# An attention, routed-expert and ternary-FFN kernel: experts numbered the other way round, and another order of work in the last stage

## The chip, the cores and the metric

The kernel runs on one core of one Trainium2 chip. The metric is the device time of one execution in microseconds (us): here the median of three runs. Five engines work side by side, each through its own instructions in program order: TensorE (PE; PEld is its weight load), VectorE (DVE), ScalarE (ACT), GpSimd (POOL) and SyncE (SP), which here only issues transfers (DMAs). They wait for one another on semaphores.

## The reference, cut to what matters

32 sequences of 100 tokens with 256 features pass four residual blocks:

```python
x = x + tanh(g_xattn[0]) * xattn0(layernorm(x), ctx, ctx)        # softmax attention over 361 context rows
x = x + tanh(g_ffn[0])   * moe(layernorm(x))                     # 8 experts, below
x = x + tanh(g_xattn[1]) * ((layernorm(x) / 10) @ ((ctx / 10).T @ ctx))     # linear attention
x = x + tanh(g_ffn[1])   * bitffn(layernorm(x))                  # ternary weights, int8-like activations
# moe:
for i in range(8):
    wi = w_flat[:, i:i+1]                    # > 0 only for a token's two best experts
    h = relu((x_flat * wi) @ w1[i].T + b1[i])
    out = where(wi > 0, h @ w2[i].T + b2[i], out)
```

In `moe` a later expert overwrites an earlier one, so each token keeps only the **higher-numbered** of its two best experts. With this input the experts 0 to 7 keep 0, 64, 324, 393, 649, 862, 508 and 400 tokens. `bitffn` is: layer norm with gamma and beta, rounding to 8-bit steps by the row's largest value, a 256 to 1024 product, gelu, rounding again, a 1024 to 256 product.

## The kernel before

All tokens stay on the chip as 25 tiles of 128 tokens (`X`). Three stages follow one another.

**Stage 1** (first attention and the routing) ends with a plan: tokens are sorted by expert into slots of 128, each expert beginning a new slot. The eight counts above fill 0, 1, 3, 4, 6, 7, 4 and 4 slots: 29 of the 32 that the loop walks; the last three do nothing on PE.

**Stage 2** (`step2` on each engine) walks the slots in expert order. For each slot POOL gathers its tokens (L494), DVE normalises them (L1264), PE transposes them (L698), DVE copies the expert's first weight into a working place (two halves, L1271 and L1283), PE multiplies (L715), ACT takes the first half through relu (L923) and DVE the second (L1278), PE multiplies by the second weight (L737), DVE scales (L1291) and ACT's queue stores the result (L917). SP loads the weights: experts 0 and 1 during stage 1, the others in pairs, each pair only when the pair ahead has landed (L391 to L396); it signals a pair as a whole:

```python
            for e in range(2, E):
                load_w1(e)
                load_w2(e)
                if e % 2 == 1:
                    sp.wait_ge(expert_in[e // 2], 64)
                    sp.sem_inc(expert_ready, 2)
```

On DVE the wait for a slot's expert (L1269) stands in the same step ahead of L1278 of the slot before.

**Stage 3** (linear attention and the ternary FFN) is a software pipeline written out by hand: a loop over 37 steps on each engine, in which a piece of work for tile t stands in step t + lag (`tile_at(step, lag)`). Order within a step is the order in the code. What a tile goes through, with the short names used from here on:

- POOL: gather of its expert output (L526), **x2** adds it to X (L507, a sum of two 128x256 arrays), **rs3** (L530, L532) and **nb3** (L515) finish the norm; later **rs4** (L510, L512), **xb** (L520, also a sum of two 128x256 arrays), inv1 and inv2 (L504, L523).
- DVE: **bn3** (L1309, L1311); **x3** (L1335), **bn4** (L1341, L1343), **h0a** (L1353) and **h0b** (L1305) (the norm times gamma, then plus beta: each reads two arrays from SBUF, h0b after rs4), **amx**, q1, q2 (L1321, L1332, L1338); **hb** (L1328); **amh**, h1s, h2 (L1346, L1349, L1301); **out** (L1317).
- ACT: xn3 (L985), xn3T (L824), **xq** (L975), **xqT** (L990), **gelu** (L971), **hq** (L964), **hqT** (L980), and the copies of S and W below (L824).
- PE: **t31** (transposes of xn3, L698), **tB** (L798), **tq** (transposes of xq, L698), **f1** (first FFN product, L787), **th** (L804), **f2** (second FFN product, L818). Beside the tiles run 32 batches, each with **S** (L756) and **W** (L766): `batches(step, quarter)` puts them in one of four places of a step, by the batch's number; so a step holds two or three of them.
- SP: loads the context of batch b once W of batch b - 8 is done (L402), and behind it in the same queue stores finished tiles (L419), whose two buffers `out` needs back.

tq and t31 write one PSUM bank (0) that xqT and xn3T read; tB and f2 write another (3) that x3 and out read. f1 of a tile needs its xqT, f2 its hqT, hb its f1.

## Time and profile before

| | |
|---|---|
| median of 3 runs | 653.27 us (653.19 to 653.69) |
| the profiled execution | 648.28 us, its span 646.5 us, mean granted clock 0.944 |
| busy share of the span | PE 88%, PEld 78%, DVE 60%, ACT 42%, POOL 29% |
| stage 1, about | 0 to 188 us |
| stage 2, first slot's product to last | 194 to 419 us |
| stage 3, first t31 to the end | 443 to 646.5 us |

A row of a timeline is one instruction or a run of like ones: start, length, engine, line, what it does, and in brackets how long the engine had been idle and what ended that. The chain of waits follows the work that ended last back through what released it. Matmuls are pipelined, so the distance from one start to the next says what a matmul costs.

### The profile page before, as it was taken

To read this page: it belongs to the slowest core of one execution; us is meant where nothing else is said; L and a number is where in the kernel's file an instruction comes from. 1 tells how busy PE (TensorE), PEld (TensorE's weight loads), DVE (VectorE), ACT (ScalarE), POOL (GpSimd) and SP (SyncE) were. 2 spreads that over 40 slices of the span, in tenths; PEclk is the share of its full clock that TensorE was granted. 3 is DMA by queue.
4 is the path that set the end of the run, shared out by engine and by line. 5 is a ranking of instruction groups with operands and counts; after the bars stand their busy time and mean duration, and the time that the engine had idled before them with its cause. 6 is when DMAs were issued, how large, how long until landed. Compare 5 with 4: busy or idle time off the path is not lost.

```text
span 646.5 us, 13296 instructions
## 1 busy us (share of the span) xinstructions
PE 569.5 (88%) x4090; PEld 502.7 (78%) x4113; DVE 387.0 (60%) x1191; ACT 271.8 (42%) x674; POOL 189.2 (29%) x394
## 2 busy tenths in 40 slices
PE   8999999999343999999999999907899989989975
PEld 7888888888233999999999999806788878878853
DVE  3665655666662344445444454451688979979882
ACT  2435545544000111122112221122588878778863
POOL 2113101110111111121111111107776757665231
PEclk8999999999758899999999999966999999999986
DMA  8996688743208961111111111137855555640000
GB/s 317 397 388 238 226 270 296 217 160 90 76 24 303 355 229 33 39 34 41 33 33 41 35 38 33 33 128 282 326 170 152 174 178 176 184 145 17 18 24 25
DMA packets 28413, 96.57 MB, mean 149 GB/s; under 512 B 3834, under 2 KB 14753, under 8 KB 25425
## 3 DMA queue, kind: packets, MB, share of 16 engines
q1 hardware_dynamic: 19392, 82.85, 36.7%
q0 software_dynamic: 2864, 7.53, 4.2%
q10 hardware_dynamic: 6112, 5.63, 2.6%
q8 instruction: 24, 0.39, 0.3%
q14 instruction: 21, 0.16, 0.1%
HBM read 85.21 MB, written 10.79 MB: 148 GB/s over the span
## 4 chain that ended last, share of the span: by engine, by line
PE 76%; DMA 6%; ACT 6%; DVE 6%; issue 4%; POOL 1%; DVEq 1%; SPq 0%; PEldq 0%; ACTq 0%; POOLq 0%
PE PS L715 16%; PE PS L737 16%; PE PS L624 7%; PE PS L604 6%; PE PS L756 5%; PE PS L766 4%; PE PS L595 4%; PE PS L635 4%; PE PS L818 3%; PE PS L787 3%; ACT W2A L980 3%; PE PS L698 2%; DMA out<-W2A 2%; DMA W2A<-in_w2m 2%; DVE W2A L1328 1%
## 5 line engine op out<-in xcount | busy, mean ns | idle before, releaser
L737 PE MATMUL PS<-W2A,WK 128*128 x464 | 107.0, 384 | 9.5 <-DVE WK L1278 9.5
L923 ACT ACTIVATE WK<-PS,WK 128x128 f32<-128x128 f32 x128 | 36.6, 368 | 164.2 <-PE PS L715 149.7
L737 PEld LDWEIGHTS PS<-W2A,WK 128*128 128x128 f32 x464 | 86.9, 193 | 20.7 <-issue 9.9
L824 ACT ACTIVATE WK<-PS 128x200 f32<-128x200 f32 (+2 forms) x162 | 50.1, 336 | 121.9 <-PE PS L698 46.2
L715 PE MATMUL PS<-WK 128*128 128x128 f32 x464 | 91.7, 280 | 1.3 <-DVE MN L1271 1.3
L715 PE MATMUL PS<-WK,MN 128*128 128x128 f32 x464 | 90.2, 276 | 0.0
L715 PEld LDWEIGHTS PS<-WK 128*128 128x128 f32 x464 | 72.3, 193 | 5.6 <-issue 3.2
L715 PEld LDWEIGHTS PS<-WK,MN 128*128 128x128 f32 x464 | 71.0, 193 | 0.0
L492 POOL COPY idx_c<-tok_u 128x1 uint32 (+1 forms) x32 | 5.9, 183 | 183.8 <-DVE WK L1264 164.7
L1291 DVE SCALAR_TENSOR_TENSOR WK<-PS,tg,b_bc 128x256 f32<-128x256 f32 x32 | 15.5, 483 | 59.5 <-PE PS L737 59.1
L824 ACT ACTIVATE W2A<-PS 128x200 f32<-128x200 f32 (+2 forms) x130 | 36.9, 328 | 30.1 <-PE PS L756 14.5
L766 PEld LDWEIGHTS PS<-W2A,W1A 128*128 128x128 f32 (+1 forms) x384 | 46.5, 191 | 3.9 <-ACT W2A L824 1.8
L766 PE MATMUL PS<-W2A,W1A 128*128 128x100 f32 (+1 forms) x384 | 47.8, 274 | 1.1 <-ACT W2A L824 1.1
L1278 DVE TENSOR_SCALAR WK<-PS,WK 128x128 f32<-128x128 f32 x128 | 36.0, 343 | 20.8 <-PE PS L715 19.9
L756 PE MATMUL PS<-W2A,W1A 128*128 128x100 f32 (+1 forms) x384 | 46.6, 272 | 0.5 <-ACT W2A L824 0.5
L756 PEld LDWEIGHTS PS<-W2A,W1A 128*128 128x128 f32 (+1 forms) x384 | 44.8, 190 | 1.9 <-ACT W2A L824 0.7
L494 POOL DMA_INDIRECT WK<-token_rows,idx_c x32 | 31.6, 987 | 24.3 <-POOL idx_c L492 24.3
L1152 DVE TENSOR_REDUCE negmax<-PS 100x1 f32<-100x361 f32 x32 | 17.0, 532 | 35.6 <-PE PS L604 35.6
L475 POOL TENSOR_TENSOR ve<-X,eps_t 128x1 f32<-128x1 f32 x25 | 4.8, 191 | 107.9 <-DVE X L1193 107.8
L526 POOL DMA_INDIRECT W2A<-slot_outputs,pos_u x25 | 28.6, 1145 | 25.3 <-DMA slot_outputs<-WK 21.1
L818 PE MATMUL PS<-w2q,W2A 128*128 128x256 bf16 x200 | 27.0, 279 | 8.9 <-ACT W2A L980 8.6
L1271 DVE COPY WK<-W1A 128x512 f32 x32 | 13.7, 427 | 34.4 <-PE PS L715 21.3
(216 smaller groups left out, 1174.2 us busy)
## 6 DMA issues: line engine op xcount, KB each, us to landing
W1A<-in_ctx_pack SPq DMA_DIRECT2D x44, 745.0 KB, 4.6
...
```

The source lines that it names most:

```text
L494: gp.indirect_dma_start(xs[:, r, :], None, rows_dram, bass.IndirectOffsetOnAxis(idx_c[:, r:r + 1], 0)).then_inc(xs_in[r], 16)
L526: gp.indirect_dma_start(yg[:, t % 2, :], None, y_dram, bass.IndirectOffsetOnAxis(pos_u[:, t:t + 1], 0)).then_inc(yg_in[t % 2], 16)
L604: last = mm(PS[0:S, SB[b % 2], 0:SK], qT[:, k, at0:at0 + S], ring1[b % RING][:, k * SK:(k + 1) * SK], start=(k == 0), stop=(k == KC - 1))
L624: last = mm(PS[:, 4, c * S:(c + 1) * S], ring1[b % RING][0:kn, at0:at0 + P], pT[0:kn, b % 2, k, :], start=(k == 0), stop=(k == 2))
L715: last = mm(PS[:, half, c * P:(c + 1) * P], w1s[k][:, cols], xsT[:, k, :], start=(k == 0), stop=(k == KC - 1))
L737: last = mm(PS[:, 4, 0:D], hT[:, c, :], W2[:, e, c, :], start=(c == 0), stop=(c == HC - 1))
L756: last = mm(PS[0:kn, 1, k * S:(k + 1) * S], ring3[b % RING3][:, c * SK + k0:c * SK + k0 + kn], xn3T[:, c, at0:at0 + S], start=(c == 0), st ...
L766: last = mm(PS[:, 2, c * S:(c + 1) * S], ring3[b % RING3][0:kn, at0:at0 + P], s1T[b % 2][0:kn, k, :], start=(k == 0), stop=(k == 2))
L818: last = mm(PS[:, 3, 0:D], hqT[:, c, :], w2q[:, c, :], start=(c == 0), stop=(c == HC - 1))
L824: return nc.scalar.activation(dst, src, ACT.Copy, **kw)
L923: last = nc.scalar.activation(hT[:, c, :], PS[:, 0, c * P:(c + 1) * P], ACT.Relu, bias=b1s[:, r, c:c + 1])
L1278: last = v.tensor_scalar(hT[:, c, :], PS[:, 1, (c - 4) * P:(c - 3) * P], b1s[:, r, c:c + 1], 0.0, ALU.add, ALU.max)
```

## The change

Two things are changed; nothing is added to or taken from the arithmetic.

**Experts.** The host hands over the experts' gate rows, weights and biases in reverse order, and the number that the routing gives an expert (`rev`, used in a largest-of and a smallest-of) runs 1 to 8 where it ran 8 to 1, so that the same tokens go to the same experts. Slots are walked as before, first expert first: their counts of slots are now 4, 4, 7, 6, 4, 3, 1 and 0.

```diff
-            gp.iota(rev[:, :], [[-1, E]], base=E, channel_multiplier=0,
+            gp.iota(rev[:, :], [[1, E]], base=1, channel_multiplier=0,
...
-        ("w1m", a["L0_ffn_w1"].transpose(2, 0, 1).reshape(KC, P, E, HID).transpose(1, 2, 0, 3).reshape(P, -1)),
+        ("w1m", a["L0_ffn_w1"][::-1].transpose(2, 0, 1).reshape(KC, P, E, HID).transpose(1, 2, 0, 3).reshape(P, -1)),
```

(The same `[::-1]` on the gate's weight and bias, b1, w2 and b2.)

**Stage 3.** The pieces of a step stand in another order on PE, ACT, DVE and POOL, with other lags; SP's order, the pieces themselves and their waits stay. On PE the shifts of W and S grow by one whole step, on ACT they stay.

```diff
             def batches(step, quarter):
-                for b in due(step, quarter, 0.62):
+                for b in due(step, quarter, 1.62):
                     weigh_rows3(b)
-                for b in due(step, quarter, 0.1):
+                for b in due(step, quarter, 1.1):
                     scores3(b)
```

Step orders, with the lag in brackets (b0 to b3 are the four places for batches):

| | before | after |
|---|---|---|
| PE | t31(0) f1(4) b0 b1 tB(2) th(5) b2 b3 tq(3) f2(5) | b0 b1 th(6) tB(3) b2 tq(4) b3 f1(4) t31(0) f2(6) |
| ACT | xn3T(1) hq(6) b0 b1 gelu(5) xq(4) hqT(6) xn3(0) xqT(4) b2 b3 | gelu(5) b0 b1 xq(4) hqT(6) xqT(4) xn3(0) b2 b3 xn3T(0) hq(5) |
| DVE | h2(7) h0b(5) bn3(0) out(8) amx(5) hb(6) q1(5) x3(4) q2(5) bn4(4) amh(6) h1s(6) h0a(4) | amx(4) bn3(0) q1(4) out(7) q2(4) amh(5) x3(3) bn4(3) h1s(5) h0a(3) h2(5) h0b(3) hb(4) |
| POOL | inv1(8) x2(2) rs4(7) nb3(3) xb(10) inv2(9) gather(0) rs3(2) | rs3(3) inv1(7) nb3(3) rs4(6) x2(2) inv2(9) xb(9) gather(0) |

As the engines then run through it, at three places. PE in a step of the middle with one W and one S, before: f2 of one tile, t31, f1, W, tB, th, S (two rows), tq, f2 of the next tile.

```order
L818 MATMUL PS<-w2q,W2A 128x256 x8
L698 MATMUL PS<-band,W2A 128x128 x2
L787 MATMUL PS<-w1q,W2A 128x512 x4
L766 MATMUL PS<-W2A,W1A 128x100 x6
L798 MATMUL PS<-band,W2A 128x128 x2
L804 MATMUL PS<-band,W2A 128x128 x8
L756 MATMUL PS<-W2A,W1A 128x100 x4
L756 MATMUL PS<-W2A,W1A 105x100 x2
L698 MATMUL PS<-band,W2A 128x128 x2
L818 MATMUL PS<-w2q,W2A 128x256 x8
```

PE in the same kind of step after, where L816 is f2, L782 th, L790 tB and L803 f1:

```order
L816 MATMUL PS<-w2q,W2A 128x256 x8
L766 MATMUL PS<-W2A,W1A 128x100 x6
L782 MATMUL PS<-band,W2A 128x128 x8
L790 MATMUL PS<-band,W2A 128x128 x2
L756 MATMUL PS<-W2A,W1A 128x100 x4
L756 MATMUL PS<-W2A,W1A 105x100 x2
L698 MATMUL PS<-band,W2A 128x128 x2
L803 MATMUL PS<-w1q,W2A 128x512 x4
L698 MATMUL PS<-band,W2A 128x128 x2
L816 MATMUL PS<-w2q,W2A 128x256 x8
```

Moved: f1 and t31 now stand ahead of f2, so that f1 is the next instruction behind its own tile's tq. DVE in the middle of stage 3 before, from h0a over h2, h0b, bn3, out, amx, hb and q1 to x3:

```order
L1353 SCALAR_TENSOR_TENSOR W2A<-X,mv,WK 128x256
L1301 RECIPROCAL amh<-amh 128x1
L1305 SCALAR_TENSOR_TENSOR W2A<-W2A,rs,WK 128x256
L1309 BN_STATS st<-X 128x6
L1311 BN_AGGR mv<-st 128x2
L1317 SCALAR_TENSOR_TENSOR W2A<-PS,inv,X 128x256
L1321 TENSOR_REDUCE amx<-W2A 128x1
L1328 SCALAR_TENSOR_TENSOR W2A<-PS,inv,W2A 128x1024
L1332 TENSOR_SCALAR amx<-amx 128x1
L1335 SCALAR_TENSOR_TENSOR X<-PS,tg,X 128x256
```

DVE after: x3, bn4 (two rows), h1s, h0a, h2, h0b, hb, amx and the next tile's bn3:

```order
L1325 SCALAR_TENSOR_TENSOR X<-PS,tg,X 128x256
L1328 BN_STATS st<-X 128x6
L1330 BN_AGGR mv<-st 128x2
L1333 TENSOR_SCALAR amh<-amh 128x1
L1337 SCALAR_TENSOR_TENSOR W2A<-X,mv,WK 128x256
L1341 RECIPROCAL amh<-amh 128x1
L1345 SCALAR_TENSOR_TENSOR W2A<-W2A,rs,WK 128x256
L1353 SCALAR_TENSOR_TENSOR W2A<-PS,inv,W2A 128x1024
L1301 TENSOR_REDUCE amx<-W2A 128x1
L1304 BN_STATS st<-X 128x6
```

Moved: between bn4 and h0b of one tile stood amh (128x1024) and now stand only two 128x1 instructions and h0a; hb stands right behind h0b. POOL before, from inv1 over x2, rs4 (two rows), nb3, xb and inv2 to the gather:

```order
L504 TENSOR_SCALAR inv<-amx,wdq 128x1
L507 TENSOR_TENSOR X<-X,W2A 128x256
L510 TENSOR_SCALAR ve<-mv 128x1
L512 TENSOR_TENSOR rs<-ve,nhalf 128x1
L515 TENSOR_SCALAR nb<-rs,mv 128x1
L520 TENSOR_TENSOR X<-X,WK 128x256
L523 TENSOR_SCALAR inv<-amh,wdq 128x1
L526 DMA W2A<-slot_outputs,pos_u 128x256
```

POOL after: inv1, nb3, rs4 (two rows), x2, inv2, xb, gather:

```order
L509 TENSOR_SCALAR inv<-amx,wdq 128x1
L512 TENSOR_SCALAR nb<-rs,mv 128x1
L515 TENSOR_SCALAR ve<-mv 128x1
L517 TENSOR_TENSOR rs<-ve,nhalf 128x1
L520 TENSOR_TENSOR X<-X,W2A 128x256
L523 TENSOR_SCALAR inv<-amh,wdq 128x1
L528 TENSOR_TENSOR X<-X,WK 128x256
L531 DMA W2A<-slot_outputs,pos_u 128x256
```

Moved: x2 now stands directly behind rs4, where it stood ahead of it.

## Rows read from the trace of the kernel before

**Rows 1.** Chain of waits, whole span, stage 2's start: start us, us, what

```profile
194.51 12.93 DMA W2A<-in_w2m
...
213.43 4.55 PE PS L715 x32
218.19 3.46 PE PS L737 x16
221.65 3.57 PE PS L715 x32
```

**Rows 2.** Timeline around the first slots, 163 to 245 us

```profile
196.47 1.14 ACT L923 ACTIVATE WK<-PS,WK 128x128 f32<-128x128 f32 x4 [3.01 <-PE PS L715]
...
207.71 0.43 DVE L1271 COPY WK<-W1A 128x512 f32 x1 [12.37 <-SPq L396]
...
209.65 3.78 PE L737 MATMUL PS<-W2A,WK 128*128 x8 [9.54 <-DVE WK L1278]
```

**Rows 3.** Stretches: stretch, its us, busy us by engine, PEclk, DMA share, GB/s

```profile
209.00:214.00 5.00, 4.35 (x12) 3.65 (x13) 1.59 (x6) 0.00 (x0) 0.00 (x0) 0.50 0.93 393
```

**Rows 4.** Timeline of PE in stage 3

```profile
474.20 1.05 PE L818 MATMUL PS<-w2q,W2A 128*128 128x256 bf16 x8
...
525.29 1.05 PE L818 MATMUL PS<-w2q,W2A 128*128 128x256 bf16 x8 [0.56 <-ACT W2A L980]
...
533.09 1.05 PE L818 MATMUL PS<-w2q,W2A 128*128 128x256 bf16 x8 [0.38 <-ACT W2A L980]
...
535.14 1.40 PE L756 MATMUL PS<-W2A,W1A 128*128 128x100 f32 x12
536.38 0.38 PE L798 MATMUL PS<-band,W2A 128*128 128x128 f32 x2
536.60 1.04 PE L804 MATMUL PS<-band,W2A 128*128 128x128 f32 x8
537.47 1.48 PE L766 MATMUL PS<-W2A,W1A 128*128 128x100 f32 x12
...
540.05 0.38 PE L698 MATMUL PS<-band,W2A 128*128 128x128 f32 x2
540.27 1.04 PE L818 MATMUL PS<-w2q,W2A 128*128 128x256 bf16 x8
...
546.35 1.05 PE L818 MATMUL PS<-w2q,W2A 128*128 128x256 bf16 x8
...
618.16 1.05 PE L818 MATMUL PS<-w2q,W2A 128*128 128x256 bf16 x8 [0.38 <-ACT W2A L980]
...
641.95 1.89 PE L818 MATMUL PS<-w2q,W2A 128*128 128x256 bf16 x8 [1.21 <-ACT W2A L980]
```

**Rows 5.** Timeline of PE, start of stage 3: tq, then t31 waiting for xqT

```profile
460.34 0.44 PE L698 MATMUL PS<-band,W2A 128*128 128x128 f32 x2
461.43 0.41 PE L698 MATMUL PS<-band,W2A 128*128 128x128 f32 x2 [0.66 <-ACT W2A L990]
```

**Rows 6.** Waits, 500 to 610 us: who waited for whom, us, times, longest us

```profile
DVE W2A L1317 <- DMA out<-W2A: 5.7, 3, 2.8
```

**Rows 7.** Timelines of DVE and POOL in the middle of stage 3

```profile
533.74 0.48 DVE L1305 SCALAR_TENSOR_TENSOR W2A<-W2A,rs,WK 128x256 f32<-128x256 f32 x1
...
540.11 0.48 DVE L1305 SCALAR_TENSOR_TENSOR W2A<-W2A,rs,WK 128x256 f32<-128x256 f32 x1
...
545.21 0.19 POOL L510 TENSOR_SCALAR ve<-mv 128x1 f32<-128x1 f32 x1 [0.38 <-DVE mv L1343]
545.49 0.55 POOL L512 TENSOR_TENSOR rs<-ve,nhalf 128x1 f32<-128x1 f32 x1
...
546.25 0.72 POOL L520 TENSOR_TENSOR X<-X,WK 128x256 f32<-128x256 f32 x1
...
546.34 0.92 DVE L1353 SCALAR_TENSOR_TENSOR W2A<-X,mv,WK 128x256 f32<-128x256 f32 x1
...
546.96 0.43 POOL L523 TENSOR_SCALAR inv<-amh,wdq 128x1 f32<-128x1 f32 x1
```

More of the change, by code:

```diff
@@ L819, in _ @@
                     last.then_inc(f2_done, 1)
+                if step < 3:
+                    keep_busy(8)
         @block.scalar
@@ L971, in _ @@
                     nc.scalar.activation(hg[:, t % 2, :], hb[:, :], ACT.Gelu).then_inc(gelu_done, 1)
+                batches(step, 0)
+                batches(step, 1)
                 if (t := tile_at(step, 4)) is not None:
@@ L981, in _ @@
                                          ACT.Identity, bias=nmagic[:, :]).then_inc(hqT_ready, 1)
+                if (t := tile_at(step, 4)) is not None:
+                    act.wait_ge(tq_done, t + 1)
+                    ge(act, f1_done, t)
+                    nc.scalar.activation(flat(xqT[:, :, :]), bank(0, KC * P),
+                                         ACT.Identity, bias=nmagic[:, :]).then_inc(xqT_ready, 1)
                 if (t := tile_at(step, 0)) is not None:
@@ L986, in _ @@
                                          scale=rs3[:, t:t + 1]).then_inc(xn3_ready, 1)
-                if (t := tile_at(step, 4)) is not None:
-                    act.wait_ge(tq_done, t + 1)
-                    ge(act, f1_done, t)
-                    nc.scalar.activation(flat(xqT[:, :, :]), bank(0, KC * P),
-                                         ACT.Identity, bias=nmagic[:, :]).then_inc(xqT_ready, 1)
                 batches(step, 2)
                 batches(step, 3)
+                if (t := tile_at(step, 0)) is not None:
+                    act.wait_ge(t31_done, t + 1)
+                    if t >= 4:
+                        act.wait_ge(s1_done, last_batch(t - 4) + 1)
+                    at0 = P * t % QR
+                    if at0 == 0 and t > 0:
+                        copy(xn3T[:, :, QR:QR + P], halves(0, P))
+                    copy(xn3T[:, :, at0:at0 + P], halves(0, P)).then_inc(xn3T_ready, 1)
+                if (t := tile_at(step, 5)) is not None:
+                    act.wait_ge(h2s_done, t + 1)
+                    ge(act, th_done, t)
+                    nc.scalar.activation(hq[:, :], hg[:, t % 2, :], ACT.Identity, bias=pmagic[:, :],
+                                         scale=amh[:, t, 2:3]).then_inc(hq_ready, 1)
         @block.vector
@@ L1311, in _ @@
                     v.bn_aggr(mv3[:, t, :], st[:, t % 2, :]).then_inc(mv3_ready, 1)
-                if (t := tile_at(step, 8)) is not None:
+                if (t := tile_at(step, 4)) is not None:
+                    dve.wait_ge(amx_done, t + 1)
+                    v.tensor_scalar(amx[:, t, 1:2], amx[:, t, 0:1], EPS, 1.0 / 127, ALU.max, ALU.mult).then_inc(q1_done, 1)
+                if (t := tile_at(step, 7)) is not None:
                     dve.wait_ge(f2_done, t + 1)
@@ L1318, in _ @@
                                            ALU.mult, ALU.add).then_inc(out_ready, 1)
+                if (t := tile_at(step, 4)) is not None:
+                    dve.wait_ge(q1_done, t + 1)
+                    v.reciprocal(amx[:, t, 2:3], amx[:, t, 1:2]).then_inc(q2_done, 1)
                 if (t := tile_at(step, 5)) is not None:
[L1320 to L1321 removed]
@@ new lines, in _ @@
+                if (t := tile_at(step, 5)) is not None:
+                    dve.wait_ge(h1s_done, t + 1)
+                    v.reciprocal(amh[:, t, 2:3], amh[:, t, 1:2]).then_inc(h2s_done, 1)
+                if (t := tile_at(step, 3)) is not None:
+                    dve.wait_ge(rstd4_ready, t + 1)
+                    dve.wait_ge(h0a_done, t + 1)
+                    v.scalar_tensor_tensor(h0[:, t % 2, :], h0[:, t % 2, :], rs4[:, t:t + 1], beta_bc,
+                                           ALU.mult, ALU.add).then_inc(h0b_done, 1)
@@ L1323, in _ @@
+                if (t := tile_at(step, 4)) is not None:
                     dve.wait_ge(f1_done, t + 1)
```

172 lines of the change are left out of this document (70 added, 102 removed).

## The prediction, made before the changed kernel was run

> **What bounds the kernel now.** I read the chain of waits first. It stays on PE for three quarters of the span, so what counts is where PE stands still. There are two such places that the change touches.
>
> At the start of stage 2 the chain leaves PE for a weight load of 12.93 us [rows 1]. The timeline shows why: expert 0 has no token and expert 1 one slot, so the second slot already needs expert 2, whose load SP began only when the first slot was under way. DVE stands 12.37 us at that slot's first weight copy [rows 2], and the relu of the first slot's second half (L1278) is queued behind that copy. PE, with all its own operands there, waits 9.54 us for this relu. It comes back at a granted clock of 0.50, the lower level of 1.2 GHz, after having done nothing for those 9.54 us [rows 2, 3]. After that PE is not held up in stage 2.
>
> In stage 3, f2 of tile 0 starts at 474.20 and f2 of tile 20 at 618.16 [rows 4]: 143.96 us for 20 steps, 7.20 each. Taking starts in one undisturbed step [rows 4]: f2, t31 and f1 together 2.05 (533.09 to 535.14), S 1.24, tB 0.22, th 0.87, W and S 2.58, hence W 1.34, and tq 0.22. A step thus costs PE 3.36 plus its batches. The batch table in the code gives, for these 20 steps, six with W S | W (kind A; the bar is th and tB), five with S | W S (B) and nine with one of each: six W | S (C), one at the end S | W (F, W just ahead of tq), two whose last batch stands behind tq (D). PE alone would need 7.28, 7.18 and 5.94. The rows show 7.80 for an A (f2 waited for ACT's hqT: 0.38 at its end), 7.18 for a B, 6.08 for a C [rows 4]. Six A and five B are 82.7; the other nine take the remaining 61.3, 6.8 each. They exceed nine times 6.08 by 6.6, and most of that is DVE's `out` waiting for its buffer's store, 5.7 us in three waits [rows 6].
>
> **The change part by part, first the experts.** The first two experts, resident since stage 1, now hold 4 + 4 slots; experts 2 and 3, which landed before 207.71 [rows 2], are wanted at the ninth slot. At 3.46 + 3.57 a slot [rows 1] that is some 56 us after the first. DVE's copy for the second slot then needs only the first half of slot one's product to be out, which it was by 196.47 [rows 2]. The relu follows the second half and is done before PE has finished the first four chunks of L737. So 9.54 us of standing go. The half of L737 after the wait took 3.78 instead of 3.46 / 2 = 1.73, and L715 behind it 4.55 instead of 3.57 [rows 1, 2]: 2.05 + 0.98 that came of the low clock go too. Together **-12.5 us**. The gathers and stores of these slots now run beside the weight loads; the bounds are 0 (the later slots of before did so with no stop on the chain) and +2. Everything else in stage 2, its 29 slots and its end, is as it was; code for the numbering costs nothing (one constant).
>
> **Stage 3, step by step.** On PE, read as a ring, W, S, tB, tq keep nearly their places; f1 and t31 move from behind f2 to ahead of it.
>
> *A new wait.* Before, f2 and t31 ran while ACT made xqT. Now in C and F steps f1 is the very next instruction behind tq. Where tq had nothing to hide it, the next instruction on PE started 1.09 us later (460.34 to 461.43), 0.66 of it idle [rows 5]. Against the 0.22 of a hidden tq that is +0.87: 5.94 + 0.87 = 6.81 in seven steps. Queued behind the waiting f1 are t31 and f2, and hb on DVE waits for f1. In A, B and D a batch of 1.24 to 1.34 stands between, which covers it.
>
> *ACT.* gelu now stands ahead of the copies for b0 and b1 and no longer between them and hqT; f2 comes 1.1 us later on PE, so its wait for hqT should go. In A what is left is tq waiting for xq behind the copy of the second batch; I put that at 0.17, between 0 and the 0.52 that an A has lost: 7.45.
>
> *DVE.* Its round of before is 6.37 us (h0b to h0b, 533.74 to 540.11 [rows 7]), full. Now bn4, rs4 on POOL, h0b and hb of a tile stand in one step. rs4 takes from 0.09 before 545.21 to 546.04, about 0.92 after bn4 [rows 7]; h1s, h0a and h2 fill 0.66 of that, so DVE idles some 0.3. Then h0b meets x2, which POOL starts the moment rs4 ends. No row shows this pair. The bounds are 0.48, as h0b always took, and 0.92, as h0a took when L520, a sum of the same size as x2, had begun 0.09 earlier: it ended 0.29 after L520 did [rows 7]. I take 0.92, since order and operands are the same. h0a in turn loses its partner (0.64 in that round, 0.48 now, an estimate from h0b's rows). Round: 6.37 - 0.16 + 0.44 + 0.3 = 6.9. It stays under the mean of PE's steps, and a C that lends 0.1 gets it back in the next A or B.
>
> The Trainium skill (SBUF — State Buffer, section on the two separate sides) says that VectorE operations with two SBUF inputs and GpSimd operations share one port pair, held for a whole instruction, the other blocked. By that rule h0b is held in every step, which speaks against this change; h0b's own rows of 0.48 give a round of 6.5 and a sum 0.6 lower. The L520 row agrees with the rule.
>
> *Stores.* A store of a tile stands on SP behind a context load that waits for a W. `out` of two tiles on comes after f1, t31, f2, hb, amx and bn3 instead of after f2 alone, so most of its 5.7 us is covered by work that precedes it anyway. In the sum this is contained in the kinds' costs.
>
> *Sum of the 20 steps:* 6 x 7.45 + 5 x 7.18 + 7 x 6.81 + 2 x 6.5 (D, between 5.94 and DVE's 6.9) = 141.3, so **-2.7**.
>
> *Ahead of them:* nb3 no longer stands behind the next tile's x2, which starts the first tiles 0.6 earlier; x2 of the fifth tile on now waits for rs4 of the first, but is not wanted before. f1 and t31 ahead of f2 and two open tq waits take part back: **-0.4**, between -2 and +1.
>
> *Behind them:* from f2 of tile 20 to the span's end are 28.3 us now (618.16 to 646.5). Followed through with the same durations, the last tile's x3 comes some 4 us behind f2 of tile 20, its f1 11 us, its f2 21.4, and the store as before 4.55 behind that start [rows 4]: 25.9, **-2.4**, between -4 and +1. The path is two steps of DVE's round and then one tile's chain alone; it is shorter because h0b follows bn4 in the same step.
>
> In all -12.5 - 2.7 - 0.4 - 2.4 = -18.0. Against the profiled 648.28 that is 630.3; the median lies 4.99 above the profiled execution, and I leave that distance as it is: 653.27 - 18.0 = **635.3**.
>
> **Rivals.**
> 1. *No wait of stage 3 is left in the steps:* tq's gap is filled because steps lag into each other. Then 6 x 7.28 + 5 x 7.18 + 9 x 5.94 = 133.0 stands for 141.3: 627.0. For: hqT's wait and the stores go. Against: f1 needs xqT of the tq right ahead, and nothing on PE may pass it; and DVE's round of 6.9 is above 5.94.
> 2. *Stage 3 is no faster:* the open tq waits and DVE's round, which then pushes tB through `out`, eat the rest: only the experts' part, 640.8. For: DVE and PE are both nearly full. Against: the A steps.
> 3. *Slower:* h0b loses twice. POOL's x2, inv2 and xb now follow rs4 without a pause; were h0b let in only behind xb, it would end 0.72 + 0.43 + 0.72 + 0.28 = 2.15 behind rs4 [rows 7] and not 1.0: a round of 8.05, 161 for the 20 steps, +17: 655. It decides from a round of 7.96, where the steps eat the 15.3 won elsewhere. Against: inv2 leaves a gap in which h0b is already waiting. The skill's rule (same page and section) gives the pair to whoever starts first, which is what would have to go against h0b twice.
> 4. *The experts' order does nothing,* because some other wait stands behind it in the first slots: 647.8. Against: xs, weights and indices of the first slots are all there in the rows; PE worked through slot one without them being late.
>
> **How the numbers follow.** Forecast 0.62, rival 1 0.12, rival 2 0.19, rival 4 0.02, rival 3 0.05. The range 628.5 to 642.5 leaves out most of rival 1 and rivals 3 and 4. About 0.2% is what a measurement can tell from no change: below 652.0 lie the forecast and rivals 1, 2 and 4, 0.94 after a little for what I have not thought of; within 0.2% 0.02; slower 0.04.
>
> **What would show it.** Experts: no DVE wait over 2 us at the first weight copies, PE without a gap between the first two slots, the clock at full there, about 12.5 us gone by the third slot. tq: f1 waiting about 0.66 for xqT in C steps and not in B. h0b near 0.9 beside x2, h0a at 0.48. A steps near 7.45, B 7.2, C 6.8. `out` waiting under 1 us for stores. Wrong would be: DVE's round over 7.2, C steps over 7.2, or f2 still waiting for hqT.

## The result, and the profile after

The changed kernel takes 632.62 us in the median (631.68 to 637.87, four runs), the kernel before 653.23 (648.96 to 653.69) beside it: a ratio of 0.9715, with a 95% interval of 0.9648 to 0.9782. The profiled execution of the changed kernel took 632.04 us, its span 630.3, against 648.28 and 646.5. The forecast of 635.3 lies 2.7 us above the median. The sum behind it agrees less well than its total: two of its four terms were wrong by 2.5 to 3.6 us each, in opposite directions, so the closeness is in part luck. One of the four executions of e7 and one of e9 below ran over 1.5% longer at a lower granted clock: it is in their medians and not in their ratios.

Both traces are cut at the same three places: x2 of tile 0 (the first sum of stage 3), f2 of tile 0, f2 of tile 20.

| us | x2 of tile 0 starts | from there to f2(0) | 20 steps | f2(20) to the end | span |
|---|---|---|---|---|---|
| before | 438.49 | 35.71 | 143.96 | 28.34 | 646.5 |
| after | 426.06 | 38.90 | 141.89 | 23.45 | 630.3 |
| difference | -12.43 | +3.19 | -2.07 | -4.89 | -16.2 |
| forecast | -12.5 | -0.4 | -2.7 | -2.4 | -18.0 |

The first column rests on these two rows of POOL's timelines, of before and then of after (start, duration, engine, line, operation, operands, and in brackets the idle time ahead and who ended it):

```profile
438.49 0.72 POOL L507 TENSOR_TENSOR X<-X,W2A 128x256 f32<-128x256 f32 x1 [0.58 <-DMA W2A<-slot_outputs,pos_u]
```

```profile
426.06 0.72 POOL L520 TENSOR_TENSOR X<-X,W2A 128x256 f32<-128x256 f32 x1 [0.53 <-DMA W2A<-slot_outputs,pos_u]
```

**Start of stage 2.** What answers to [rows 1 to 3], in the chain of waits after: the slots follow each other without a stop.

```profile
193.91 3.81 PE PS L715 x32
197.94 3.46 PE PS L737 x16
201.39 3.57 PE PS L715 x32
```

DVE's first copy for the second slot, which stood 12.37 us in [rows 2], now waits for PE alone (DVE's timeline), and the stretch that ran at 0.50 [rows 3] runs at 1.00 (stretch, its us, busy us by engine PE, PEld, DVE, ACT, POOL, granted clock, DMA share, GB/s):

```profile
196.27 0.43 DVE L1271 COPY WK<-W1A 128x512 f32 x1 [1.37 <-PE PS L715]
```

```profile
209.00:214.00 5.00, 5.00 (x40) 4.79 (x40) 3.22 (x11) 1.53 (x5) 1.15 (x2) 1.00 0.88 324
```

**The steps of stage 3.** PE's timeline after, two steps of kind B and C in the middle; it answers to [rows 4] (L816 f2, L782 th, L790 tB, L698 tq or t31, L756 S, L766 W, L803 f1).

```profile
522.66 1.04 PE L816 MATMUL PS<-w2q,W2A 128*128 128x256 bf16 x8
523.53 1.40 PE L756 MATMUL PS<-W2A,W1A 128*128 128x100 f32 x12
524.77 1.04 PE L782 MATMUL PS<-band,W2A 128*128 128x128 f32 x8
526.01 0.41 PE L790 MATMUL PS<-band,W2A 128*128 128x128 f32 x2 [0.20 <-DVE W2A L1315]
526.26 1.48 PE L766 MATMUL PS<-W2A,W1A 128*128 128x100 f32 x12
...
530.12 1.04 PE L816 MATMUL PS<-w2q,W2A 128*128 128x256 bf16 x8
...
534.64 0.38 PE L698 MATMUL PS<-band,W2A 128*128 128x128 f32 x2
535.82 0.81 PE L803 MATMUL PS<-w1q,W2A 128*128 128x512 bf16 x3 [0.79 <-ACT W2A L972]
536.46 0.38 PE L698 MATMUL PS<-band,W2A 128*128 128x128 f32 x2
536.68 1.04 PE L816 MATMUL PS<-w2q,W2A 128*128 128x256 bf16 x8
```

The B step lasts 7.46 (522.66 to 530.12): behind th, tB does not start at once, since it waits for DVE's `out` (L1315). The C step lasts 6.56, with f1 waiting 0.79 for xqT (L972) behind tq (534.64), as in [rows 5]. By kind the 20 steps are: six A of 7.31 (before 7.80), five B of 7.53 (7.18), seven C and F of 6.80 (from 6.46 to 7.38), two D of 6.38. The longest C holds a second wait, of tB for `out`:

```profile
589.74 0.41 PE L790 MATMUL PS<-band,W2A 128*128 128x128 f32 x2 [0.62 <-DVE W2A L1315]
```

DVE and POOL in that B step, which answer to [rows 7] (L1337 h0a, L1345 h0b, L515 and L517 rs4, L520 x2):

```profile
521.26 0.48 DVE L1337 SCALAR_TENSOR_TENSOR W2A<-X,mv,WK 128x256 f32<-128x256 f32 x1
...
522.46 0.85 DVE L1345 SCALAR_TENSOR_TENSOR W2A<-W2A,rs,WK 128x256 f32<-128x256 f32 x1 [0.64 <-POOL rs L517]
...
529.36 0.94 DVE L1345 SCALAR_TENSOR_TENSOR W2A<-W2A,rs,WK 128x256 f32<-128x256 f32 x1 [0.65 <-POOL rs L517]
```

```profile
521.31 0.48 POOL L515 TENSOR_SCALAR ve<-mv 128x1 f32<-128x1 f32 x1 [1.75 <-DVE mv L1330]
521.88 0.55 POOL L517 TENSOR_TENSOR rs<-ve,nhalf 128x1 f32<-128x1 f32 x1
522.40 0.63 POOL L520 TENSOR_TENSOR X<-X,W2A 128x256 f32<-128x256 f32 x1
```

h0b takes 0.85 to 0.94 beside x2, and the round from h0b to h0b is 6.90. The first half of rs4 (L515), which starts beside h0a, takes 0.48; in [rows 7], not beside h0a, it took 0.19. The waits after, 480 to 600 us (who for whom, us in total, times, longest), answer to [rows 6] with their last line:

```profile
DVE W2A L1345 <- POOL rs L517: 10.0, 16, 0.6
...
PE PS L803 <- ACT W2A L972: 4.8, 6, 0.8
...
PE PS L790 <- DVE W2A L1315: 2.3, 7, 0.6
...
DVE W2A L1315 <- DMA out<-W2A: 1.1, 2, 0.8
```

**Ahead of the steps,** where 3.2 us were lost. ACT's timeline and then PE's (L956 gelu, L824 copies of batches):

```profile
449.41 0.66 ACT L824 ACTIVATE W2A<-PS 128x256 f32<-128x256 f32 x2 [0.63 <-PE PS L698]
450.08 1.28 ACT L956 ACT_TABLE_LOAD   x1
451.38 1.06 ACT L956 ACTIVATE W2A<-W2A 128x1024 f32<-128x1024 f32 x1
452.34 0.47 ACT L824 ACTIVATE W2A<-PS 128x200 f32<-128x200 f32 x2
```

```profile
450.45 0.38 PE L790 MATMUL PS<-band,W2A 128*128 128x128 f32 x2
452.86 1.58 PE L766 MATMUL PS<-W2A,W1A 128*128 128x100 f32 x12 [2.03 <-ACT W2A L824]
...
454.50 2.45 PE L756 MATMUL PS<-W2A,W1A 128*128 128x100 f32 x12
456.75 1.67 PE L803 MATMUL PS<-w1q,W2A 128*128 128x512 bf16 x4
```

The first gelu loads ACT's function table. Before, that load stood behind the copies:

```profile
463.98 0.48 ACT L824 ACTIVATE W2A<-PS 128x200 f32<-128x200 f32 x2 [1.44 <-PE PS L756]
464.48 1.28 ACT L971 ACT_TABLE_LOAD   x1
```

Now the copy on which W waits stands behind load and gelu. PE does nothing for 2.03 us, and then S takes 2.45 instead of 1.40 and f1 1.67 instead of 0.8 to 1.03: from 455 to 458 us the granted clock is 0.50, the lower level (1.2 GHz).

**Behind the steps,** where 4.9 were won, the granted clock is 0.88 after and was 0.72 before (stretches of after, then of before):

```profile
607.00:631.00 24.00, 13.48 (x87) 9.01 (x84) 13.72 (x29) 13.21 (x15) 6.13 (x13) 0.88 0.08 28
```

```profile
620.00:647.00 27.00, 15.76 (x79) 10.53 (x77) 12.89 (x27) 12.61 (x14) 4.80 (x11) 0.72 0.07 25
```

The last f2 now starts 3.66 us before the end (626.64 to 630.3), in [rows 4] 4.55.

### The profile page after: what moved, and what is told of

It is laid out like the page before. It is cut to its first block, busy times and chain, and to the rows that moved or that the text cites. A ratio compares the mean times of both kernels' runs of the same rounds, so it can differ in the third digit from the quotient of the medians.

```text
span 630.3 us, 13296 instructions
## 1 busy us (share of the span) xinstructions
PE 563.0 (89%) x4090; PEld 499.2 (79%) x4113; DVE 387.7 (62%) x1191; ACT 273.7 (43%) x674; POOL 192.6 (31%) x394
## 3 DMA queue, kind: packets, MB, share of 16 engines
q0 software_dynamic: 2864, 7.53, 4.6%
## 4 chain that ended last, share of the span: by engine, by line
PE 76%; DVE 11%; issue 4%; ACT 3%; DMA 2%; POOL 2%; DVEq 1%; PEldq 0%; SPq 0%; ACTq 0%; POOLq 0%
PE PS L715 17%; PE PS L737 16%; PE PS L624 7%; PE PS L604 6%; PE PS L756 5%; PE PS L766 4%; PE PS L595 4%; PE PS L635 4%; DVE W2A L1353 2%; PE PS L803 2%; PE PS L698 2%; PE PS L782 2%; PE PS L816 2%; PE PS L613 1%; PE PS L637 1%
## 5 line engine op out<-in xcount | busy, mean ns | idle before, releaser
L737 PE MATMUL PS<-W2A,WK 128*128 x464 | 105.0, 379 | 0.0
L824 ACT ACTIVATE WK<-PS 128x200 f32<-128x200 f32 (+2 forms) x162 | 50.1, 336 | 121.8 <-PE PS L698 46.1
L766 PE MATMUL PS<-W2A,W1A 128*128 128x100 f32 (+1 forms) x384 | 47.9, 275 | 2.7 <-ACT W2A L824 2.7
L766 PEld LDWEIGHTS PS<-W2A,W1A 128*128 128x128 f32 (+1 forms) x384 | 45.4, 191 | 3.8 <-ACT W2A L824 3.4
L824 ACT ACTIVATE W2A<-PS 128x200 f32<-128x200 f32 (+2 forms) x130 | 36.9, 323 | 25.7 <-PE PS L698 15.1
L756 PE MATMUL PS<-W2A,W1A 128*128 128x100 f32 (+1 forms) x384 | 47.5, 276 | 0.5 <-ACT W2A L824 0.5
L756 PEld LDWEIGHTS PS<-W2A,W1A 128*128 128x128 f32 (+1 forms) x384 | 45.1, 193 | 0.8 <-ACT W2A L824 0.7
L531 POOL DMA_INDIRECT W2A<-slot_outputs,pos_u x25 | 26.0, 1038 | 26.7 <-DMA slot_outputs<-WK 21.8
L1353 DVE SCALAR_TENSOR_TENSOR W2A<-PS,inv,W2A 128x1024 f32<-128x1024 f32 x25 | 31.9, 1274 | 3.4 <-PE PS L803 3.4
L1322 DVE TENSOR_REDUCE amh<-W2A 128x1 f32<-128x1024 f32 x25 | 30.2, 1207 | 2.6 <-ACT W2A L956 2.5
```

What stands on the lines that cost most here:

```text
L737: last = mm(PS[:, 4, 0:D], hT[:, c, :], W2[:, e, c, :], start=(c == 0), stop=(c == HC - 1))
L756: last = mm(PS[0:kn, 1, k * S:(k + 1) * S], ring3[b % RING3][:, c * SK + k0:c * SK + k0 + kn], xn3T[:, c, at0:at0 + S], start=(c == 0), st ...
L766: last = mm(PS[:, 2, c * S:(c + 1) * S], ring3[b % RING3][0:kn, at0:at0 + P], s1T[b % 2][0:kn, k, :], start=(k == 0), stop=(k == 2))
L824: return nc.scalar.activation(dst, src, ACT.Copy, **kw)
L1322: v.tensor_reduce(amh[:, t, 0:1], hg[:, t % 2, :], AX, ALU.max, apply_absolute_value=True).then_inc(amh_done, 1)
L1353: v.scalar_tensor_tensor(hb[:, :], flat(PS[:, 4:6, :]), inv1[:, t:t + 1], b1_bc, ALU.mult, ALU.add).then_inc(hb_ready, 1)
```

## The experiments

The first slot of stage 2 starts anywhere from 193.91 to 201.56 us in these traces, with the same code ahead of it (last section). So the experiments on stage 3 are read from the cuts above, and the timed medians stand beside them. The 20 steps of the same code repeat within 0.5 us, and all of that 0.5 lies in one step: from f2 of tile 6 to f2 of tile 7, where `out` waits for a store, take 7.13 in the changed kernel, 7.22 in e2 and 7.60 in e5. The parts ahead and behind repeat within 0.1 or differ by up to 1.1: ahead of the steps (35.71 and 36.79 with the old order) because one gather landed 1.2 us later, behind them (28.34 and 27.32) where the clock fell at another place. "Stage 3" is the time from x2 of tile 0 to the end of the span: 208.01 before, 204.24 after. Each ratio is to the kernel before, timed again beside the run.

| run | median us | ratio to before, 95% | to f2(0) | 20 steps | drain | stage 3 |
|---|---|---|---|---|---|---|
| e1, experts alone | 638.44 | 0.9786 [0.9715, 0.9857] | 36.79 | 143.91 | 27.32 | 208.02 |
| e2, stage 3 alone | 648.52 | 0.9926 [0.9886, 0.9965] | 38.86 | 141.90 | 23.48 | 204.24 |
| e3, f2 ahead of f1 | 642.94 | 0.9836 [0.9785, 0.9887] | 37.05 | 146.72 | 27.28 | 211.05 |
| e4, x2 ahead of rs4 | 631.58 | 0.9676 [0.9628, 0.9725] | 36.51 | 138.84 | 25.04 | 200.39 |
| e5, table early | 633.01 | 0.9675 [0.9607, 0.9743] | 35.80 | 142.33 | 23.47 | 201.60 |
| e6, e4 and bn3 early | 632.54 | 0.9683 [0.9637, 0.9729] | 38.89 | 138.65 | 23.53 | 201.07 |
| e7, th between tq and f1 | 660.84 | 1.0154 [1.0077, 1.0231] | 37.83 | 167.80 | 22.83 | 228.46 |
| e9, batch behind tq | 634.95 | 0.9685 [0.9601, 0.9769] | 37.70 | 141.11 | 23.80 | 202.61 |
| e10, all moves | 626.21 | 0.9591 [0.9538, 0.9644] | 35.05 | 136.00 | 23.71 | 194.76 |
| e11, all but bn3 | 627.12 | 0.9604 [0.9547, 0.9662] | 34.92 | 136.63 | 25.05 | 196.60 |
| e12, before, clock held | 649.61 | 0.9942 [0.9910, 0.9975] | 36.62 | 143.81 | 25.01 | 205.44 |

### The two parts apart

e1 is the kernel before with this alone (and the other expert inputs turned round likewise):

```diff
-            gp.iota(rev[:, :], [[-1, E]], base=E, channel_multiplier=0,
+            gp.iota(rev[:, :], [[1, E]], base=1, channel_multiplier=0,
-        ("gate", a["L0_ffn_gate_w"]),
+        ("gate", a["L0_ffn_gate_w"][::-1]),
```

> The kernel before with the experts' numbers reversed alone (rank, gate, weights and biases), its last stage untouched. Theory (the two parts add up): the 9.54 us stop and the low clock behind it go, 12.5 to 12.9 us of span, and stage 3 takes its old 215.8 us from f2 of tile 0 less what the fill took, that is f2 of tile 0 at about 461.5, 20 steps of 143.9 and a drain of 28.3: span 633.7, about 640.6 by the median. Rival (the drain's gain of 4.9 us in the changed kernel is not of the new order but of where the clock falls, which moves with the stage's start): the drain comes out at 24 to 26 with the old order too, span about 630 to 632.

e2 is the changed kernel with exactly these lines turned back.

> The changed kernel with the experts numbered as before; only the last stage's order and lags are new. Theory: stage 2 as before with its 9.54 us stop; then, as in the changed kernel's trace, a fill 3.6 us longer, 20 steps of 141.9 and a drain of 23.5 instead of 28.3: span about 643.1, 3.4 under the 646.5 of before, ratio about 0.995. Rival (the drain's gain depends on the clock and not on the order): a drain of 26 to 28, span 646 to 648, ratio 0.998 to 1.003.

The parts add up. Stage 3 takes 208.02 in e1 and 204.24 in e2, within 0.01 us what it took before and after (in e1 by chance: its two outer parts differ from before by 1.1 and -1.0), and x2 of tile 0 starts at 426.18 in e1, 12.31 earlier than before. That these starts may be compared rests on stage 2 beginning at nearly the same time in the three traces (194.35 before, 193.91 after, 194.56 in e1). Counted from the first slot's product, x2 of tile 0 comes 243.1 to 245.6 us later in the four traces with the old numbering and 231.3 to 232.7 in the ten with the new one; the means are 12.4 apart. The product of the two ratios is 0.9714, the measured one 0.9715. So the experts' order is worth 12.3 to 12.4 us, and the new stage 3 is worth 3.8, whatever lies ahead of it. The rival for the drain, in the form written down, falls: the time behind f2 of tile 20 goes with the order (27.32 with the old one, 23.48 with the new one) and not with where stage 3 starts. That the clock has the larger part in the difference all the same is shown by e12 below. Two numbers of mine were off: e2's span came out at 646.9 because its stage 2 began at 197.09 instead of 194.35 and x2 of tile 0 4.17 later than before; and e1's way to f2(0) is 1.1 longer and its drain 1.0 shorter than before's, with the same instructions.

### What was lost ahead of the steps

e5 puts one tiny Gelu behind ACT's last store of stage 2; nothing else is changed.

```diff
+            nc.scalar.activation(rowsum[0:S, 0:1], rowsum[0:S, 0:1], ACT.Gelu)
             for step in range(STEPS3):
                 if (t := tile_at(step, 5)) is not None:
                     act.wait_ge(hb_ready, t + 1)
```

> The changed kernel with one tiny Gelu of 100x1 on ACT put at the end of stage 2, so that the table is loaded there and not ahead of gelu of tile 0. Theory (the fill's loss of 3.6 us is the 1.28 us table load, now ahead of two copies on which W waits, and the low clock behind that stop): W's wait of 2.03 us falls under 0.8, the S and f1 behind it take 1.4 and 0.8 instead of 2.45 and 1.67, and f2 of tile 0 comes 2.0 to 3.2 us earlier, at 461.8 to 463.0. Rival (the loss is gelu itself ahead of the copies, 1.06 us, and one step's f1 and t31 more): f2 of tile 0 comes at most 1.3 us earlier.

ACT's timeline and PE's in e5:

```profile
420.70 1.28 ACT L951 ACT_TABLE_LOAD   x1 [1.46 <-DVE WK L1291]
...
452.57 1.06 ACT L956 ACTIVATE W2A<-W2A 128x1024 f32<-128x1024 f32 x1 [0.45 <-DVE W2A L1353]
```

```profile
454.05 1.58 PE L766 MATMUL PS<-W2A,W1A 128*128 128x100 f32 x12 [1.16 <-ACT W2A L824]
...
455.69 1.40 PE L756 MATMUL PS<-W2A,W1A 128*128 128x100 f32 x12
456.93 1.03 PE L803 MATMUL PS<-w1q,W2A 128*128 128x512 bf16 x4
```

W waits 1.16 instead of 2.03, S and f1 run at the full clock, and the way to f2 of tile 0 is 35.80, no longer than with the old order (35.71 to 36.79). The theory's 2.0 to 3.2 us are 3.1, counted from x2 of tile 0; counted from the span's start f2 came only 0.46 earlier, since this execution's x2 came 2.64 later. A wait of 1.16 is left, above the 0.8 I had written: gelu's own 1.06 still stands ahead of the copy. Not all of the 3.1 is the load's. 0.6 was won before it: in the first 8 us of stage 3 the granted clock was 0.68 and not 0.50, and f1 of tile 0 came 21.70 behind x2 instead of 22.28. 0.87 is the shorter wait. The other 1.65 is the low clock behind the wait: from f1 to f2 of tile 0 it took 16.62 in the changed kernel, in e2 and in e6, and 14.97 in e4, where the same wait of 2.03 was not followed by a fall of the clock (S 1.40). The clock fell behind this wait in the changed kernel, e2, e3 and e6, and not in e4, e7 and e9. So it is shown that moving the load takes 0.87 us of standing off the path; that it also keeps the clock up is not shown.

The Trainium skill (ScalarE: Activation LUTs, section What ACT_TABLE_LOAD costs) gives about 1283 ns for the load itself, which the 1.28 agrees with; the further drain that it adds, to 2.66 us, does not show in these rows, where the copy ends at 450.07 and gelu starts at 451.38.

### What makes the B steps long

e4 swaps two blocks on POOL:

```diff
+                if (t := tile_at(step, 2)) is not None:
+                    pool.wait_ge(yg_in[t % 2], 16 * (t // 2 + 1))
+                    gp.tensor_tensor(X[:, t, 0:D], X[:, t, 0:D], yg[:, t % 2, :], ALU.add)...
                 if (t := tile_at(step, 6)) is not None:
                     pool.wait_ge(mv4_ready, t + 1)
...
-                if (t := tile_at(step, 2)) is not None:
```

> The changed kernel with one move on POOL: x2 stands ahead of rs4 in its step, so that it has ended when rs4 releases h0b. Theory (h0b takes 0.85 to 0.94 us because x2 holds it off, and DVE's round of 6.9 us is what makes tB wait for out and the B steps 7.5 long): h0b takes 0.48, the round of two full steps falls to 6.5, B steps fall from 7.53 to 7.2 to 7.3, and the 20 steps of stage 3 from 141.9 to 139.8 to 140.6 us. Rival (the B steps are long because out stands behind hb, which stands behind f1): h0b takes 0.48, DVE waits longer elsewhere, B steps stay at 7.45 and more, the 20 steps at 141.3 to 142.

DVE's timeline in e4, and below it POOL's:

```profile
518.51 0.49 DVE L1345 SCALAR_TENSOR_TENSOR W2A<-W2A,rs,WK 128x256 f32<-128x256 f32 x1 [0.65 <-POOL rs L520]
...
525.05 0.49 DVE L1345 SCALAR_TENSOR_TENSOR W2A<-W2A,rs,WK 128x256 f32<-128x256 f32 x1 [0.65 <-POOL rs L520]
```

```profile
525.24 0.81 POOL L528 TENSOR_TENSOR X<-X,WK 128x256 f32<-128x256 f32 x1
```

The theory holds, and by more than it said: h0b takes 0.49, the round is 6.54 (518.51 to 525.05), B steps last 7.07 to 7.18 and the 20 steps 138.84, 3.05 less. Of this 2.1 lie in the five B steps. (The ways ahead and behind, 36.51 and 25.04, differ from the changed kernel's mostly by the clock: in e4 it was at 0.50 from 20.8 us behind f2 of tile 20 to the end, and the last f2 took 1.78.) tB's waits for `out` go from 2.3 us to

```profile
PE PS L790 <- DVE W2A L1315: 0.4, 2, 0.2
```

So it was DVE's round, lengthened by the pair of h0b and x2, that stretched the B steps by way of `out` and tB. Now xb on POOL, which starts behind h0b's start, takes 0.81 instead of 0.64 to 0.73: who starts second is held up. That is the rule of the Trainium skill (SBUF — State Buffer, section on the two separate sides) that the prediction weighed, seen from either side. The block is not whole in these rows: h0b of the changed kernel ends 0.28 us behind x2 (523.31 and 523.03) and alone takes 0.48.

e6 adds to e4 a move on DVE: bn3 of the next tile goes into h0b's wait for rs4 (the block now stands just ahead of h0b's).

```diff
-            for step in range(STEPS3):
+            for step in range(-1, STEPS3):
...
-                if (t := tile_at(step, 0)) is not None:
-                    dve.wait_ge(x2_ready, t + 1)
...
+                if (t := tile_at(step, -1)) is not None:
+                    dve.wait_ge(x2_ready, t + 1)
+                    v.bn_stats(st[:, t % 2, :], X[:, t, 0:D]).then_inc(stat3_seq, 1)
...
```

> The run with x2 ahead of rs4, and besides on DVE bn3 of the next tile put into the wait of h0b for rs4 (one step earlier, just ahead of h0b). Theory (DVE's idle 0.65 us a step behind bn4 is a term of its round, and the round decides): h0b waits under 0.1, the round falls to 5.9, no tB waits for out, and with A 7.3, B 7.2, C 6.8, D 6.0 the 20 steps take 138.5 to 139.8 us. Rival (with h0b at 0.48 PE alone decides): no more than 0.4 us below the run with x2 alone moved.

The rival was right: h0b's waits, 10.7 us in e4, are 0.6 in all, but the 20 steps take 138.65, only 0.2 less. (That lies in the theory's range too, but only because e4 had already come lower than forecast.) The shortest rounds fell to 6.34 to 6.42 and not to 5.9. With h0b at 0.49 the round was no longer the bound.

### f1's wait behind tq

Three ways of filling the 0.8 us were tried. e3 puts f2 between tq and f1 (the added and the removed lines are f2's, the two between them f1's):

```diff
                 batches(step, 3)
+                if (t := tile_at(step, 6)) is not None:
+                    pe.wait_ge(hqT_ready, t + 1)
...
                 if (t := tile_at(step, 4)) is not None:
                     pe.wait_ge(xqT_ready, t + 1)
...
-                if (t := tile_at(step, 6)) is not None:
-                    pe.wait_ge(hqT_ready, t + 1)
...
```

> The changed kernel with one move on PE: f2 stands right behind the last batch and ahead of f1, so in C steps tq, f2, f1. Theory A (f1's wait for xqT right behind tq is a term of the sum): f1 in C waits under 0.1 instead of 0.8 us, C steps fall from 6.8 towards 6.1, and the 20 steps to 137 to 139 us. Theory B (DVE's round of 6.9 us is the bound): f1's wait goes, but a wait of tB for out takes its place, C steps stay at 6.6 to 6.9 or B steps grow, and the 20 steps take 140.5 to 142.

Both theories missed: 146.72, 4.8 more than the changed kernel. f1's wait is gone from the waits, but t31, which stands behind f1, comes later too, and so do ACT's copy of xn3 and hq behind it. The waits of PE in e3, 480 to 600 us:

```profile
PE PS L782 <- ACT W2A L992: 3.5, 9, 0.6
...
PE PS L756 <- ACT W2A L824: 1.4, 3, 0.5
...
PE PS L790 <- DVE W2A L1315: 0.8, 2, 0.5
```

th waits for hq (L992) and S for a copy, neither of which PE's list of the changed kernel has. The three waits shown are 5.7 us in the stretch; that they are the whole of the loss I have not shown.

e7 moves th instead (from ahead of tB to ahead of f1), and on ACT xqT ahead of hqT so that f1 is not held by it.

```diff
-                if (t := tile_at(step, 6)) is not None:
-                    pe.wait_ge(hq_ready, t + 1)
...
                 batches(step, 3)
+                if (t := tile_at(step, 6)) is not None:
+                    pe.wait_ge(hq_ready, t + 1)
...
```

> The changed kernel with th on PE moved from ahead of tB to between tq (and the last batch) and f1, and on ACT xqT ahead of hqT, so that th's 0.87 us fill f1's wait for xqT without f1, t31 or f2 coming later. Theory A (f1's wait in C steps is lost PE time): f1 waits under 0.1 instead of 0.8, C steps fall to 6.1 to 6.3, the 20 steps to 138 to 139.5 us. Theory B (DVE's round of 6.9 decides, tB now reaches out 0.9 us sooner): the time goes to tB's wait for out, which grows from 0.2 to 0.6 to over 0.9 us in every step, and the 20 steps stay at 141 to 143 us.

Both missed again, by far: 167.80. The waits of e7, 480 to 600 us, say why:

```profile
ACT W2A L972 <- PE PS L796: 18.8, 15, 1.7
...
PE PS L698 <- ACT W2A L977: 11.6, 14, 0.8
```

ACT takes its work in order. hqT (L972) now waits for the late th, 18.8 us in all; xn3 (L977) is queued behind it, so t31 on PE waits 11.6 for xn3, and behind t31's copy stand hq and the next gelu. A move on PE that adds nothing to PE's work had put a stop into ACT's queue. (What the swap of xqT and hqT on ACT did by itself was not tried.)

e9 moves no other engine's work past anything: in the steps with nothing between tq and f1, the batch ahead of tq goes behind it, where ACT had its copies all along.

```diff
-                batches(step, 2)
+                late = not any(due(step, 3, shift) for shift in (1.62, 1.1))
+                if not late:
+                    batches(step, 2)
                 if (t := tile_at(step, 4)) is not None:
...
+                if late:
+                    batches(step, 2)
```

> The changed kernel with one move on PE: where no batch stands between tq and f1 (C and F steps), the batch just ahead of tq goes behind it, so that its 1.3 us cover f1's wait for xqT and neither f1 nor th is moved past another engine's work. Theory A (f1's wait behind tq is lost time, 0.8 us in seven steps): f1 waits under 0.1, C and F steps fall from 6.8 to 6.0 to 6.2 and the 20 steps from 141.9 to 137 to 138.5 us. Theory B (DVE's round of 6.9 us is the next bound, no more than 0.5 us lower): f1's wait goes, but C steps stay at 6.5 to 6.9 or the B steps grow by as much, and the 20 steps take 139.5 to 142 us.

f1 waits no more, and the 20 steps take 141.11, only 0.8 less, which lies in theory B's range. tB's wait for `out` is longer than in the changed kernel (2.3 us):

```profile
PE PS L790 <- DVE W2A L1319: 3.9, 8, 1.5
...
DVE W2A L1319 <- DMA out<-W2A: 2.1, 2, 1.9
```

But theory B's mechanism is not what the steps show. No B step grew (7.46 to 7.70, as in the changed kernel), and of the seven C and F steps five lost 0.3 to 0.5. One step, from f2 of tile 6 to f2 of tile 7, grew from 7.13 to 7.90: in it `out` waited 1.88 us for its buffer's store, and tB 1.47 for `out`. The other nineteen steps lost 1.55 together. So the move gave 1.55 us, of which the wait for a store took back 0.77; this is the step that already differs between executions of the same code.

### Both waits, and a faster version

e10 has e4, e6, e5 and e9 together, and besides matmuls of ones on PE in the waits of the last four steps; e11 is the same without the move of bn3.

> The changed kernel with all moves together: x2 ahead of rs4, bn3 in h0b's wait, the batch behind tq, the Gelu table loaded at the end of stage 2, and matmuls of ones into a free bank in the waits of the last four steps. If the terms add up: from x2 of tile 0 to f2 of tile 0 33 to 36 us, 20 steps of 134 to 136 (A 7.3, B 7.1, C 6.0 to 6.2, DVE's round 5.9 not in the way), a drain of 21.5 to 23: stage 3 190 to 194 us instead of 204.2, span about 617 to 621 where x2 of tile 0 starts at 426. Rival (something else than DVE's round and f1's wait holds the steps, the chain through hq on ACT for one): 20 steps of 138 to 139, stage 3 at 196 to 199.

> The same without the move of bn3, so that DVE's round stays at 6.5 us. Theory (DVE's round bounds once f1's wait is gone): C steps cannot fall below about 6.4 on average between the others, and the 20 steps take 1.5 to 3 us more than with bn3 moved. Rival (the round is not full over a mean step of 6.8): within 0.5 us of it.

e10 takes 626.21 us, 4.1% below the kernel before; its stage 3 is 194.76, 9.5 below that of the changed kernel and just above the theory's 190 to 194. The 20 steps take 136.00. In e11 they take 136.63: e4 alone gave 3.05 and e9 alone 0.78, both (with e5 and the matmuls of ones, which lie outside these steps) 5.26. The sum is exceeded by 1.43, but 1.07 of that lies in the one step where e9 stood for a store (6.68 in e11, 7.90 in e9). In the other nineteen steps the two give 2.90 and 1.55 alone and 4.81 together: apart from 0.36 they simply add, since they act mostly in different steps (e4 in B, e9 in C and F). bn3's move is worth 0.6 us in the steps, nearer to the rival than to the theory. The drain did not get shorter: 23.71 at a granted clock of 1.00 throughout, so in the new order the clock no longer sets the drain. (e11's 25.05 is no loss of order: the last f2 starts 20.08 us behind f2 of tile 20 in both, and the difference lies behind it, at the last store.) Whether e10 beats e11 in its total can't be told from these medians.

### What was won behind the steps

e8 and e12 are the kernel before with matmuls of ones into a free PSUM bank. In e8 they also followed the last f2 and kept PE busy for 9.54 us behind the work (median 657.17, ratio 1.0055 [1.0015, 1.0095]); e12, whose edit this is, leaves these out.

```diff
+                if step == 29:
+                    keep_busy(12, 1)
                 if (t := tile_at(step, 5)) is not None:
                     pe.wait_ge(hq_ready, t + 1)
...
                     last.then_inc(th_done, 1)
+                    if step >= 26:
+                        keep_busy(24, 1)
```

> The kernel before with matmuls of 128x128 ones added on PE into a free PSUM bank while it waits in the last four steps (24 behind each th, 12 ahead of the last th); nothing else. In the kernel before, f1, th and f2 of the last four tiles run at the lower clock (1.8 to 1.9 us instead of 0.87 to 1.05). Theory (half of the drain's gain in the changed kernel is the clock that does not fall): the granted clock stays at 1.00 in the drain, and the 28.3 us from f2 of tile 20 to the end fall to 24.8 to 26.3. Rival (the old drain is paced by DVE and ACT, whose chain the clock does not touch, and the gain is of the new order): 27.3 to 28.5 us.

> The kernel before with matmuls of ones in PE's waits of the last four steps, as in the earlier run, but none behind the last f2 (there 168 of them had kept PE busy for 9.5 us after the work). Theory: the granted clock stays at 1.00, the last f2 starts 21.3 us behind f2 of tile 20 and the span ends 3.7 us after it: a drain of 25.0 instead of 28.3, of which the changed kernel's 23.5 leaves 1.5 for the order. Rival (fillers take part of what the clock gives): 26 to 28.

The last 24 us of e12, and its last f2:

```profile
626.00:650.00 24.00, 17.64 (x192) 14.30 (x189) 13.65 (x28) 13.36 (x15) 4.79 (x11) 1.00 0.08 29
```

```profile
646.43 1.05 PE L822 MATMUL PS<-w2q,W2A 128*128 128x256 bf16 x8
```

The clock stays at 1.00, the last f2 starts 3.7 us before the span's end (650.1), and the drain is 25.01: 3.3 us of the drain of before (2.3 of e1's) were the low clock. In e8 the steps behind f2(20) are the same (5.88, 5.87, 5.38, 4.21). The new order's 23.45 leaves 1.6 for the order itself. The medians agree in size with this: e12's is 2.5 us below that of the kernel before beside it (652.09).

## Why the prediction was right, and where it was not

**The experts: right.** -12.5 forecast, -12.43 in the changed kernel, -12.31 alone in e1. All signs named are there: no wait over 1.37 at the first weight copies (the sign was under 2), no gap between the first slots, the clock at 1.00. Of the bounds 0 to +2 for gathers beside loads, the lower one held. Rival 4 falls.

**The 20 steps: right in the sum, by errors that cancel.** 141.3 forecast, 141.89 measured. C and F were 6.81 and are 6.80 in the mean, but that too is partly luck. f1's wait of 0.79 and the drawn-out tq came as read from [rows 5] (tq to f1 1.18 in place of 1.09). The work around them got cheaper: f2, t31 and f1, put at 2.05 from [rows 4], take 1.73 in the new order (f2 0.87, f1 0.64, t31 0.22 from start to start), so a C step in which f1 alone waits lasts 6.56. Two of the seven are longer (7.13 and 7.38), since tB waited for `out` in them, and they lift the mean. B was put at 7.18 and took 7.53, 1.8 us too little for five; A was put at 7.45 and took 7.31, and D 6.38 instead of 6.5, 1.1 too much. The step that failed is that a round of 6.9, because it "stays under the mean of PE's steps", was put at no cost: the mean is not what counts where tB of a step waits for `out` of the same round. e4 shows it, since a round of 6.54 brings B to 7.07 to 7.18. The round was right where nothing else held DVE (6.90 to 6.99; its terms add up to 6.95), and h0b's 0.92 too (0.85 to 0.94). Its idle part was 0.65 instead of 0.3, since rs4 ended 1.21 behind bn4 and not 0.92, and the working part 0.3 to 0.4 shorter to match. `out` waited 1.1 us for stores in two waits, near the sign of under 1 us.

**Ahead of the steps: wrong by 3.6 us, outside its bounds of -2 to +1.** The step that failed is ACT's: "gelu now stands ahead of the copies for b0 and b1" was followed only for hqT and the steady steps. The first gelu brings the table load with it, a row of ACT's timeline of before that I did not carry over; it now stands ahead of a copy that PE waits for, and the clock fell behind that stop. With the load out of the way, and with a clock that rose sooner and did not fall (e5), the part is 35.80, 0.1 longer than before instead of 0.4 shorter. nb3 did come about 0.5 earlier, as said (x2 to t31 of tile 0: 3.88 after, 4.37 before).

**Behind them: wrong by 2.5 us, outside its bounds of -4 to +1.** The working took the low clock of [rows 4] over to the new order: the store "as before 4.55 behind that start" came after 3.66, which is 0.9 of the 2.5. The rest is the last f2, put at 21.4 behind f2 of tile 20 and found at 19.79; which duration was too long there the prediction does not show. e12 gives the size of the clock's part: with the clock held, the old drain is 25.01. The gain that the forecast put down to the shorter chain, 2.4, is 1.6; 3.3 came from the clock.

**The total.** Span for span the forecast was 18.0 and the result 16.2. The median came out lower all the same, because the distance of 4.99 us from the profiled execution to the median, which I left as it was, is only 0.58 for the changed kernel. What that distance is made of is not shown, since the other executions left no trace. The stretch ahead of stage 2 can hold it: in e12, whose code is the same up to stage 3 as that of before, the first slot starts at 201.56 instead of 194.35. Of the 20.6 us between the medians, 16.2 are shown by the two traces; the other 4.4 lie within what executions differ by, and the interval of the ratio, some 14 to 23 us, holds both. That the median lies so near the forecast is luck to this extent. The 0.2% that the prediction took a measurement to tell from no change was too small: this interval reaches 0.7% to either side.

**The rivals.** Rival 1 (no wait left) did not come: f1's wait and DVE's round are both there. e10, with both eased, came to 136.0 and not 133. Rival 2 (no faster, DVE's round pushing tB through `out`) had the right mechanism, and even its price was near: e4 gives back 3.05 us of the steps. Stage 3 got faster all the same, since the A steps fell from 7.80 to 7.31 and f2, t31 and f1 cost 0.2 to 0.3 less a step. Rival 3 (a second loss of the pair) did not come: h0b never took over 0.95.
